# A transformer block on one TensorE queue: two weighings in a row, maxima further ahead, and the second batch's layer norm moved

## The chip, the cores and the metric

The kernel runs on one core of a Trainium2 chip. The metric is the device time of one execution in microseconds, the median of the runs shown. Five engines work side by side, each with its own queue of instructions in order: TensorE (PE), VectorE (DVE), ScalarE (ACT), GpSimd (POOL) and SyncE (SP, which only issues DMAs here). They meet through semaphores.

## What is computed

Input x has 4 batches of 512 tokens and 512 features, in float32. One transformer block: layer norm, attention with 16 heads of 32 features, the result added to x, a second layer norm, a gated feed-forward part with a 2-of-4 sparsification of its 2048 hidden values, and its result added too.

```python
x = x + attn(layernorm(x))            # q, k, v, o each: x W^T + b + 0.5 (x B^T) A^T, rank 16
attn = softmax(q k^T / sqrt(32)) v    # per head
h = silu(x wg) * (x wu)               # keep the 2 largest |h| of each 4
x = x + sparse(h) @ wd
```

## The kernel before, in words

Most products are computed in three float32r matmuls of high and low parts (`three`, L384 to L387): high x high, high x low, low x high. A float32 operand is rounded to its high part by ScalarE; VectorE subtracts to get the low part.

The attention part is a loop of 16 **slots** n, one for each group of four heads of each batch (n = 4b + slot). A slot has 16 **units** u. In unit u TensorE computes the scores of 128 keys for one head (L508: one matmul with 97 rows, three stacked products and a row that subtracts the row maximum), and ScalarE takes their exponential into `probs` (L942). Unit u is key tile u // 4, head u % 4. `probs` holds two key tiles. `scores` of unit u waits for the exponential of unit u - 2, for there are two score banks (L502).

Beside the scores TensorE does in each slot, at units written out by hand:
- **projections** for later slots (`windows`, L62): four windows of four units, in each of which one output (q, k, v or o, later up or gate) is made of 4 chunks of 3 matmuls. `PROJECT_AT` (L43) puts chunk 0 at the second unit of a window, chunk 1 at the third, 2 and 3 at the fourth. All go through bank 7 in turn; the next window's chunk 0 waits until the bank is free (`bank_free`, L389). For q and k that takes two steps at the next window's first unit (`leaving`, L80): ScalarE writes the high part (L841 and the line before it, recorded as L819), then VectorE the low part (`qk_lo`, L1066). v is copied by ScalarE alone, o is added by VectorE alone.
- **weighings** (`weigh`, L530): the exponentials of a key tile times v, for four heads at once in four column strips of 32 of bank 6, added over the four key tiles. It stands at units 4, 8, 12 and at unit 0 of the next slot. ScalarE's exponentials of key tile kt wait for the weighing of kt - 2 (L937), and ScalarE copies bank 6 away at unit 1 (`keep_o`).
- **ones-products** (`sums`, L544) at unit 4: the sums of the previous slot's exponentials, which GpSimd has added up over the key tiles (L801), in four column strips of bank 5. VectorE transposes them (`keep_sum`, L1095) and later takes the reciprocal.
- **maxima** (`maxima`, L511): plain q k products, each of 32 rows, for four heads in four row strips, into banks 2 to 5. VectorE reduces all four banks (`reduce`, L1073, 2.29 us). A slot needs four of these (t = 0 to 3); they stand at units 0, 6, 8 (9 in a batch's second slot) and 12 (`max_units`, L107), and belong to the next slot, the last one to the one after it.
- **transposed maxima** (`transpose_max`, L528) at the end of unit 11, once all four reductions are done. ScalarE copies the result at unit 12 and stores it into the score operand by a DMA.
- **transposes of the normalised x** for the next batch (`transpose_x`, L493), in the second slot of a batch: three at unit 3, one at unit 7, into banks 2 to 4. For the second batch they stand in slot 1 at units 8, 10, 12, 14, all into bank 7. ScalarE (`ln_hi`) and VectorE (`ln_lo`) read them out. The statistics (`x_stats`) of the second batch are VectorE's at units 2 and 3 of slot 0, its normalising at units 7 to 14 of slot 0.

Ahead of the loop stands a start in which the LoRA products are added to the weights, the first batch is normalised and transposed, and the first q, k and v are projected. TensorE's first instruction there is a LoRA product that waits for GpSimd's `lora_lo` (L573). Behind the loop stands the feed-forward part, which the change leaves alone.

## Time and profile before

| | us |
|---|---|
| median of 3 runs | 948.69 |
| lowest, highest | 944.54, 948.72 |
| the profiled execution | 949.43 |
| its span, first to last instruction | 947.5 |
| TensorE busy in the span | 923.3 (97%) |
| VectorE busy | 614.8 (65%) |
| ScalarE busy | 354.8 (37%) |
| GpSimd busy | 313.1 (33%) |
| mean granted TensorE clock | 0.993 |

Busy time is the union of an engine's instructions. A matmul's duration overlaps the next one's, so prices of matmuls are read from start to start. The granted clock is given as a share of 2.4 GHz; 0.5 is the lower of its two levels, 1.2 GHz. The attention part fills the first 425 us or so, the feed-forward part the rest.

### The profile page before, as it was taken

How to read it: one execution, taken by the hardware profiler on the slowest of the kernel's cores; microseconds unless marked ns; L12 is line 12 of the kernel's file. 1: busy time of each engine (PE TensorE's matmuls, PEld its weight loads, DVE VectorE, ACT ScalarE, POOL GpSimd, SP SyncE). 2: the span in 40 equal slices, each digit the busy share in tenths (PEclk: the TensorE clock that was granted, in tenths of full speed). 3: DMA queues.
4: the chain of work that ended last, by engine and by line, in shares of the span. 5: the costliest groups of instructions: out<-in, count | busy, mean ns of one | idle time of the engine just before them, and what ended most of it. 6: DMA issues, size and time to landing. Idle time of an engine off the chain costs nothing.

```text
span 947.5 us, 11963 instructions
## 1 busy us (share of the span) xinstructions
PE 923.3 (97%) x4416; PEld 671.4 (71%) x4416; DVE 614.8 (65%) x757; ACT 354.8 (37%) x577; POOL 313.1 (33%) x241
## 2 busy tenths in 40 slices
PE   4989899999999999999999999999999999999998
PEld 3655455655665566567888888888888888888886
DVE  6765777677767777877767555644765365557437
ACT  3335555555555555663322312213212213122120
POOL 4446777787778777882100000000000000000000
PEclk9979999999999999999999999999999999999999
DMA  6522423352336236701302101002010002010012
GB/s 255 115 64 67 112 68 90 89 157 68 90 90 156 68 90 178 223 4 42 111 1 71 64 1 44 1 1 78 12 45 1 0 24 66 1 45 23 23 44 89
DMA packets 27304, 65.66 MB, mean 69 GB/s; under 512 B 4720, under 2 KB 4976, under 8 KB 25456
## 3 DMA queue, kind: packets, MB, share of 16 engines
q1 hardware_dynamic: 26592, 64.25, 24.1%
q8 instruction: 36, 0.59, 0.3%
q10 hardware_dynamic: 656, 0.66, 0.2%
q14 instruction: 20, 0.16, 0.1%
HBM read 32.25 MB, written 7.34 MB: 42 GB/s over the span
## 4 chain that ended last, share of the span: by engine, by line
PE 93%; DVE 5%; ACT 1%; DMA 1%; issue 0%; POOL 0%; DVEq 0%; POOLq 0%
PE bank L385 16%; PE bank L386 15%; PE bank L387 15%; PE max_banks L385 9%; PE max_banks L386 9%; PE max_banks L387 9%; PE bank L508 7%; PE bank L540 6%; PE max_banks L522 3%; DVE neg_max L1073 2%; PE max_banks L554 1%; PE bank L488 1%; PE bank L496 1%; PE max_banks L496 1%; DMA lora_raw<-lora_in 1%
## 5 line engine op out<-in xcount | busy, mean ns | idle before, releaser
L942 ACT ACTIVATE probs<-bank 128x512 f32<-128x512 f32 x256 | 152.2, 596 | 115.0 <-PE bank L508 114.6
L801 POOL TENSOR_TENSOR p_sum<-p_sum,probs 128x512 f32<-128x512 f32 x128 | 175.0, 1392 | 13.8 <-ACT probs L942 12.7
L1073 DVE TENSOR_REDUCE neg_max<-max_banks 128x4 f32<-128x2048 f32 x64 | 146.6, 2291 | 34.7 <-PE max_banks L522 34.0
L801 POOL TENSOR_TENSOR p_sum<-probs 128x512 f32<-128x512 f32 x64 | 84.3, 1347 | 82.3 <-PE max_banks L554 72.0
L508 PE MATMUL bank<-stack 97*128 97x512 f32 x256 | 110.6, 433 | 0.1
L1251 DVE TENSOR_TENSOR h<-max_banks,silu 128x512 f32<-128x512 f32 x30 | 20.7, 691 | 92.4 <-PE max_banks L387 92.3
L818 ACT ACTIVATE hT_hi<-h 128x2048 fp32r<-128x2048 f32 x15 | 28.8, 1917 | 133.7 <-PE bank L387 85.1
L385 PE MATMUL bank<-xn2T_hi,gu_hi 128*128 128x512 f32 x192 | 74.8, 390 | 0.0
L385 PE MATMUL max_banks<-xn2T_hi,gu_hi 128*128 128x512 f32 x192 | 74.8, 390 | 0.0
L387 PE MATMUL max_banks<-xn2T_hi,gu_lo 128*128 128x512 f32 x192 | 74.7, 389 | 0.0
L387 PE MATMUL bank<-xn2T_hi,gu_lo 128*128 128x512 f32 x192 | 74.7, 389 | 0.0
L386 PE MATMUL bank<-xn2T_lo,gu_hi 128*128 128x512 f32 x192 | 74.7, 389 | 0.0
L386 PE MATMUL max_banks<-xn2T_lo,gu_hi 128*128 128x512 f32 x192 | 74.7, 389 | 0.0
L508 PEld LDWEIGHTS bank<-stack 97*128 97x128 f32 x256 | 48.4, 190 | 37.1 <-issue 14.0
L540 PE MATMUL bank<-probs,v_sb 128*32 128x512 f32 x512 | 68.2, 604 | 1.2 <-ACT probs L942 0.7
L974 ACT ACTIVATE silu<-max_banks 128x512 f32<-128x512 f32 x34 | 20.2, 597 | 122.4 <-PE max_banks L387 122.4
L1251 DVE TENSOR_TENSOR h<-bank,silu 128x512 f32<-128x512 f32 x30 | 20.6, 688 | 65.4 <-PE bank L387 65.3
L982 ACT ACTIVATE h_abs<-h 128x512 f32<-128x512 f32 x64 | 39.8, 626 | 42.5 <-DVE h L1251 42.5
L1297 DVE TENSOR_TENSOR hT_lo<-h,hT_hi 128x2048 fp32r<-128x2048 f32 x15 | 34.4, 2292 | 31.7 <-ACT hT_hi L818 31.7
L385 PE MATMUL max_banks<-dn_hi,hT_hi 128*128 128x512 f32 x120 | 47.1, 392 | 0.0
L387 PE MATMUL max_banks<-dn_hi,hT_lo 128*128 128x512 f32 x120 | 46.7, 390 | 0.0
L386 PE MATMUL max_banks<-dn_lo,hT_hi 128*128 128x512 f32 x120 | 46.7, 389 | 0.0
(173 smaller groups left out, 1955.3 us busy)
## 6 DMA issues: line engine op xcount, KB each, us to landing
stack<-qk_parts SPq DMA_DIRECT2D x192, 128.0 KB, 2.4
gu_raw<-w_gu_in SPq DMA_DIRECT2D x16, 512.0 KB, 3.6
x_in<-x_in SPq DMA_DIRECT2D x8, 512.0 KB, 5.3
x_res<-x_in SPq DMA_DIRECT2D x16, 256.0 KB, 3.0
dn_raw<-w_down_in SPq DMA_DIRECT2D x4, 1024.0 KB, 4.9
x_dram<-x_res SPq DMA_DIRECT2D x12, 256.0 KB, 2.4
x_in<-x_dram SPq DMA_DIRECT2D x6, 512.0 KB, 8.6
y<-x_dram SPq DMA_DIRECT2D x3, 1024.0 KB, 7.5
```

The source lines that it names most:

```text
L385: nc.tensor.matmul(dst, a_hi, b_hi, start=first, stop=False)
L386: nc.tensor.matmul(dst, a_hi, b_lo, start=False, stop=False)
L387: return nc.tensor.matmul(dst, a_lo, b_hi, start=False, stop=last)
L508: nc.tensor.matmul(ps_s[u % 2][:], held[0:STACK + 1, 1, j, kt * P:(kt + 1) * P], held[0:STACK + 1, 0, j, :], start=True, stop=True).then_i ...
L540: mm = nc.tensor.matmul(ps_o[j * HD:(j + 1) * HD, :], v_sb[:, kt, head * HD:(head + 1) * HD], probs[:, kt % 2, j, :], start=kt == 0, stop= ...
L801: nc.gpsimd.tensor_tensor(p_sum[:, j, :], a, probs[:, kt % 2, j, :], ALU.add)\
L818: return nc.scalar.activation(dst, src, ACT.Copy)
L942: nc.scalar.activation(probs[:, kt % 2, j, :], ps_s[u % 2][:], ACT.Exp, scale=SCALE)\
L982: nc.scalar.activation(h_abs[:, j, :], h[:, j, :], ACT.Abs).then_inc(abs_done, 1)
L1073: nc.vector.tensor_reduce(neg_max[:, n % 2, t:UNITS:TT], max_banks[:], AX.X, ALU.max, negate=True)\
L1251: nc.vector.tensor_tensor(h[:, j, :], src, silu[:, j % 2, :], ALU.mult).then_inc(h_ready, 1)
L1297: nc.vector.tensor_tensor(hT_lo[:], h[:], hT_hi[:].bitcast(F32), ALU.subtract).then_inc(hT_lo_done, 1)
```

## The change

TensorE: 16 matmuls of the identity with itself ahead of its first LoRA product. Weighings stand in pairs: key tiles 0 and 1 at unit 8, tiles 2 and 3 at unit 0 of the next slot. Ones-products go into bank 6, the weighings' bank, between the two. Maxima stand at units 0, 4, 8, 12 (0, 6, 10, 13 in a batch's second slot, others in slots 0 and 1) and belong to the next slot's t = 2, 3 and to the t = 0, 1 of the slot after it. The transposed maxima come at unit 7 (8 or 10 in some slots). The last window of a slot is projected at units 14 and 15, two chunks each. The order of windows in slots 0 to 2 differs, and slot 1 has a third projection, slot 2 one fewer. The transposes of the next batch's x stand in one block of sixteen, at unit 3, or unit 9 in slot 1, into banks 2 to 5. The second batch's statistics move to units 9 and 10 of slot 0, its normalising to slot 1; later batches are normalised at units 2, 5, 9, 10 of their first slot. The row of maxima is stored ahead of the exponential and not behind it. GpSimd's inverse deviation of the second batch comes one key tile later.

```diff
--- before.py
+++ after.py
@@ -40,22 +40,23 @@
-PROJECT_AT = {1: (0,), 2: (1,), 3: (2, 3)}
-MAX_T_UNIT = 11
+PROJECT_AT = {w * GH + u: chunks for w in range(KK - 1) for u, chunks in {1: (0,), 2: (1,), 3: (2, 3)}.items()}
+PROJECT_AT.update({UNITS - 2: (0, 1), UNITS - 1: (2, 3)})
 SUM_UNIT = 4
 RECIP_UNIT, NORM_UNIT = (6, 12, 6, 6), (7, 14, 7, 7)
 O_HI_AT = ({13: (1,)}, {}, {9: (2,), 13: (1,)}, {9: (1,)})
 O_LO_AT = ({14: (1,)}, {}, {10: (2,), 14: (1,)}, {10: (1,)})
 BN_AT, AGGR_AT = {2: (0,), 3: (1,), 14: (2, 3)}, 15
-NORMALISE_AT = {3: 0, 5: 1, 10: 2, UNITS + 2: 3}
-BN0_AT, AGGR0_AT, NORMALISE0_AT = {2: (0, 1), 3: (2, 3)}, 3, {7: (0,), 10: (1,), 11: (2,), 14: (3,)}
-LN_AT = {3: (0, 1, 2), 7: (3,)}
-LN_FIRST_AT = {8: 0, 10: 1, 12: 2, 14: 3}
+NORMALISE_AT = {2: 0, 5: 1, 9: 2, 10: 3}
+BN0_AT, AGGR0_AT, NORMALISE0_AT = {9: (0, 1), 10: (2, 3)}, 12, {1: 0, 3: 1, 5: 2, 7: 3}
+LN_UNIT, LN_FIRST_UNIT = 3, 9
 DN_HI_AT = (2, 4, 5, 6)
 UP_PART, GATE_PART = slice(1, 2), slice(0, 1)
 GU_LO_AT = {UNITS * n + u: what for n, u, what in (
     (NG - 3, 6, (0, UP_PART)), (NG - 3, 10, (1, UP_PART)), (NG - 2, 2, (2, UP_PART)), (NG - 2, 5, (0, GATE_PART)),
     (NG - 2, 8, (3, UP_PART)), (NG - 2, 11, (1, GATE_PART)), (NG - 1, 1, (2, GATE_PART)), (NG - 1, 5, (3, GATE_PART)))}
+WARM_UP = 16
 LN1_PE_AT = {8: 0, 10: 1, 12: 2, 14: 3}
@@ -66,8 +67,8 @@
             GROUPS * LAST + 3: tuple(("gate", j) for j in range(J))}.get(n, (None,) * 4)
     if b == 0 and slot < GROUPS - 1:
-        return ((("q", 2), ("v", 2), ("k", 2), ("v", 3)), (("q", 3), ("k", 3), None, None),
-                (("q", 4), ("k", 4), ("q", 5), ("k", 5)))[slot]
+        return ((("q", 2), ("k", 2), ("v", 2), ("v", 3)), (("q", 3), ("k", 3), None, ("q", 4)),
+                (("k", 4), ("q", 5), None, ("k", 5)))[slot]
     first = (("v", TT * b + 2), ("o", TT * (b - 1)), ("o", TT * (b - 1) + 2), ("v", TT * (b + 1)))[slot]
     if first[0] == "v" and first[1] >= NT:
         own = (None, None)
@@ -104,14 +105,19 @@
 PJ = bank_uses()
-def max_units(n):
-    return (0 if n else 2, 6, 9 if n % GROUPS == 1 else 8, 13 if n == 1 else 12)
-def maxima_at(n, u):
-    w = u // GH
-    return (n + 1, w + 1) if w < KK - 1 else (n + 2, 0)
+def maxima_units(n):
+    of = ((n + 1, 2), (n + 1, 3), (n + 2, 0), (n + 2, 1))
+    if n == 0:
+        return {1: (1, 1), 4: (1, 2), 7: (1, 3), 11: (2, 0), 14: (2, 1)}
+    if n == 1:
+        return dict(zip((0, 4, 12, 15), of))
+    return dict(zip((0, 6, 10, 13) if n % GROUPS == 1 else (0, 4, 8, 12), of))
+def max_t_unit(n):
+    return 10 if n == 0 else 8 if n > 1 and n % GROUPS == 1 else 7
 def block_kernel(nc, x, wqkvo, lora, bias_cols, bo_rows, w_gu, w_down, out):
@@ -192,7 +198,7 @@
         banks += [ctx.enter_context(nc.psum_tensor(f"bank{i}", [P, 512], F32)) for i in range(6, 8)]
         ps_s, ps_m, ps_o, ps_pj = banks[0:2], banks[2:6], banks[6], (banks[7], banks[6])
-        ps_maxT, ps_ln, ps_sum = ps_m[0], (ps_m[0], ps_m[1], ps_m[2], ps_m[1]), ps_m[3]
+        ps_maxT, ps_ln = ps_m[0], ps_m
         ps_lora = [[banks[i] for i in of] for of in ((0, 2, 0, 2), (1, 3, 4, 5), (0, 1, 0, 1), (0, 1, 0, 1))]
         ps_ln0 = (banks[4], banks[5], banks[7], banks[6])
         ps_gate0, ps_ln1, ps_sum_last = banks[2:6], banks[7], banks[7]
@@ -531,7 +537,8 @@
                 pe.wait_ge(exp_done, UNITS * n + GH * (kt + 1))
                 wait_free(pe, ("v", TT * (n // GROUPS) + kt))
                 if kt == 0 and n:
-                    pe.wait_ge(o_evac, n)
+                    pe.wait_ge(sum_kept, n)
                 if kt == 0 and n == 0:
                     wait_free(pe, ("v", 1))
@@ -543,13 +550,13 @@
             def sums(n):
                 pe.wait_ge(psum_added, ADDS * (n + 1))
-                dst = ps_sum
                 if n == NG - 1:
                     pe.wait_ge(ln_done, TT * (BATCHES + 2))
                     dst = ps_sum_last
-                elif n < NG - 2:
-                    pe.wait_ge(m_done, TT * (n + 2) + 2)
+                else:
+                    pe.wait_ge(o_evac, n + 1)
+                    dst = ps_o
                 for j in range(GH):
                     mm = nc.tensor.matmul(dst[j * HD:(j + 1) * HD, :], ones[:], p_sum[:, j, :], start=True, stop=True)
                 mm.then_inc(sum_ready, 1)
@@ -569,6 +576,10 @@
                 for term in range(3):
                     lora(m, c, term)
+            pe.wait_ge(consts_ready, 3)
+            for _ in range(WARM_UP):
+                nc.tensor.matmul(banks[6][:, 0:P], ident[:], ident[:], start=True, stop=True)
             pe.wait_ge(lora_lo_done, 1)
             for c in range(2):
@@ -618,37 +629,32 @@
                 b, slot = divmod(n, GROUPS)
                 for u in range(UNITS):
                     scores(n, u)
-                    if u % GH == 0 and (n or u):
-                        weigh(*((n, u // GH - 1) if u else (n - 1, KK - 1)))
+                    if u == 0 and n or u == UNITS // 2:
+                        for kt in range(2):
+                            weigh(*((n, kt) if u else (n - 1, 2 + kt)))
                     if u == SUM_UNIT and n:
                         sums(n - 1)
-                    if u in max_units(n):
-                        ahead, t = maxima_at(n, u)
+                    if u in maxima_units(n):
+                        ahead, t = maxima_units(n)[u]
+                        if n == 1 and t == 0 or slot == 1 and b and t == TT - 1:
+                            pe.wait_ge(ln_done, TT * (b + 2))
                         if ahead < NG:
-                            if slot == 1 and b and u // GH in (1, 2):
-                                pe.wait_ge(ln_done, TT * (b + 1) + 2 + u // GH)
-                            if u // GH == 1 and n:
-                                pe.wait_ge(sum_kept, n)
                             maxima(ahead, t)
-                    if slot == 1 and b and u == 2 * GH + 1 or n == 2 and u == 0:
+                    if slot == 1 and b and u == 2 * GH + 1:
                         pe.wait_ge(ln_done, TT * (b + 2))
                     key = windows(n)[u // GH]
-                    if key and u % GH in PROJECT_AT:
-                        for c in PROJECT_AT[u % GH]:
+                    if key and u in PROJECT_AT:
+                        for c in PROJECT_AT[u]:
                             project(key, c)
-                    if n == 1 and u in LN_FIRST_AT:
-                        t = LN_FIRST_AT[u]
-                        wait_free(pe, ("k", 3))
-                        if t:
-                            pe.wait_ge(ln_done, TT + t)
-                        transpose_x(1, t, ps_ln1)
-                    if slot == 1 and b and u in LN_AT:
-                        for t in LN_AT[u]:
-                            if n + 1 < NG:
-                                pe.wait_ge(m_done, TT * (n + 1) + 2 + u // GH)
+                    if n == 1 and u == LN_FIRST_UNIT or slot == 1 and b and u == LN_UNIT:
+                        if n == 1:
+                            pe.wait_ge(maxT_done, n + 2)
+                        else:
+                            pe.wait_ge(m_done, TT * (n + 1) + 3)
+                        for t in range(TT):
                             transpose_x(b + 1, t, ps_ln[t])
                     if n == NG - 1 and u in LN1_PE_AT:
                         t = LN1_PE_AT[u]
@@ -656,7 +662,7 @@
                         if t:
                             pe.wait_ge(ln_done, TT * (BATCHES + 1) + t)
                         transpose_x(BATCHES + 1, t, ps_ln1)
-                    if u == MAX_T_UNIT and n + 1 < NG:
+                    if u == max_t_unit(n) and n + 1 < NG:
                         transpose_max(n + 1)
             def gate_or_up(q, j, part):
@@ -713,6 +719,7 @@
                                    dn_hi[:, j, :], dn_lo[:, j, :], j == 0, j == J - 1)
                     mm.then_inc(down_ready, 1)
+            weigh(NG - 1, KK - 2)
             weigh(NG - 1, KK - 1)
             gate_up(1, 0)
             sums(NG - 1)
@@ -787,7 +794,7 @@
                     for t in range(2 * slot - 2, 2 * slot):
                         add_bias(b - 1, t)
                 for kt in range(1, KK):
-                    if n == 0 and kt == 2:
+                    if n == 0 and kt == KK - 1:
                         inverse_deviation(1)
                     for j in range(GH):
                         pool.wait_ge(exp_done, UNITS * n + GH * kt + j + 1)
@@ -930,8 +937,9 @@
                         keep_v(key[1])
                     elif key and key[0] == "up":
                         keep_up(key[1])
-                    if u == MAX_T_UNIT + 1 and n + 1 < NG:
+                    if u == max_t_unit(n) + 1 and n + 1 < NG:
                         max_row(n + 1)
+                        store_row(n + 1)
                     act.wait_ge(s_ready, UNITS * n + u + 1)
                     if j == 0 and (n or kt >= 2):
                         act.wait_ge(pv_done, KK * n + kt - 1)
@@ -943,15 +951,11 @@
                         .then_inc(exp_done, 1)
                     if u == 1 and n:
                         keep_o(n - 1)
-                    if u == MAX_T_UNIT + 1 and n + 1 < NG:
-                        store_row(n + 1)
                     for back in O_HI_AT[slot].get(u, ()):
                         if n >= back:
                             oT_hi_part(n - back)
-                    if n == 1 and u in LN_FIRST_AT:
-                        ln_hi(1, LN_FIRST_AT[u], ps_ln1)
-                    if slot == 1 and b and u in LN_AT:
-                        for t in LN_AT[u]:
+                    if n == 1 and u == LN_FIRST_UNIT or slot == 1 and b and u == LN_UNIT:
+                        for t in range(TT):
                             ln_hi(b + 1, t, ps_ln[t])
                     if n == GROUPS * LAST + 1 and u in (5, 9):
                         gu_hi_part(0, u // 8)
@@ -1092,7 +1096,7 @@
                 dve.wait_ge(sum_ready, n + 1)
                 if n:
                     dve.wait_ge(o_norm, n)
-                nc.vector.transpose(recip[:], (ps_sum_last if n == NG - 1 else ps_sum)[:]).then_inc(sum_kept, 1)
+                nc.vector.transpose(recip[:], (ps_sum_last if n == NG - 1 else ps_o)[:]).then_inc(sum_kept, 1)
             def reciprocal(n):
@@ -1182,22 +1186,17 @@
                 for u in range(UNITS):
                     key = leaving(n, u)
-                    if n == 1 and u - 1 in LN_FIRST_AT:
-                        ln_lo(1, LN_FIRST_AT[u - 1], ps_ln1)
-                    if slot == 1 and b and u == 8:
-                        ln_lo(b + 1, TT - 1, ps_ln[TT - 1])
                     if key and key[0] in ("q", "k"):
                         qk_lo(key)
                     elif key and key[0] == "o":
                         add_o(b - 1, key[1] % TT)
-                    if slot == 1 and b and u == 4:
-                        for t in range(TT - 1):
+                    if n == 1 and u == LN_FIRST_UNIT + 1 or slot == 1 and b and u == LN_UNIT + 1:
+                        for t in range(TT):
                             ln_lo(b + 1, t, ps_ln[t])
                     if u == SUM_UNIT and n:
                         keep_sum(n - 1)
-                    if u in max_units(n):
-                        ahead, t = maxima_at(n, u)
+                    if u in maxima_units(n):
+                        ahead, t = maxima_units(n)[u]
                         if ahead < NG:
                             reduce(ahead, t)
                     if u == RECIP_UNIT[slot] and n:
@@ -1214,11 +1213,10 @@
                             x_stats(layer, t, x_in[:, t, :])
                         if u == (AGGR_AT if n else AGGR0_AT):
                             aggregate(layer)
-                    if n == 0:
-                        for t in NORMALISE0_AT.get(u, ()):
-                            normalise(1, t)
-                    if b and UNITS * slot + u in NORMALISE_AT:
-                        normalise(b + 1, NORMALISE_AT[UNITS * slot + u])
+                    if n == 1 and u in NORMALISE0_AT:
+                        normalise(1, NORMALISE0_AT[u])
+                    if slot == 0 and b and u in NORMALISE_AT:
+                        normalise(b + 1, NORMALISE_AT[u])
                     if UNITS * n + u in GU_LO_AT:
                         gu_lo_part(0, *GU_LO_AT[UNITS * n + u])
                     if n == GROUPS * LAST + 2:
```

## Rows read from the trace of the kernel before

**Rows 1.** The page's busy times.

```profile
PE 923.3 (97%) x4416; PEld 671.4 (71%) x4416; DVE 614.8 (65%) x757; ACT 354.8 (37%) x577; POOL 313.1 (33%) x241
```

**Rows 2.** Busy time by stretch: TensorE, weight loads, VectorE, ScalarE, GpSimd, granted clock, DMA share, GB/s.

```profile
50.40:78.70 28.30, 25.45 (x110) 15.78 (x106) 19.64 (x20) 11.39 (x21) 17.21 (x14) 0.82 0.09 35
...
78.70:102.00 23.30, 20.05 (x115) 10.47 (x113) 13.43 (x12) 13.49 (x25) 14.61 (x13) 1.00 0.30 69
...
124.80:424.80 300.00, 298.76 (x1613) 179.13 (x1612) 223.83 (x221) 170.09 (x305) 229.06 (x171) 1.00 0.42 108
...
22.93:26.50 3.57, 3.57 (x9) 2.83 (x10) 3.16 (x5) 1.80 (x3) 0.00 (x0) 0.54 0.00 0
...
50.40:53.90 3.50, 3.50 (x15) 2.02 (x11) 2.29 (x1) 1.85 (x4) 2.05 (x2) 0.52 0.69 274
...
60.96:67.60 6.64, 6.64 (x17) 4.58 (x18) 2.29 (x1) 1.19 (x2) 2.40 (x2) 0.50 0.01 2
```

**Rows 3.** Waits of TensorE, whole span: engine, line, releaser, total, times, longest.

```profile
PE bank L385 <- DVE qk_parts L1066: 2.9, 1, 2.9
...
PE max_banks L528 <- DVE neg_max L1073: 1.3, 1, 1.3
```

**Rows 4.** Timeline of the start: start us, duration us, engine, line, operation.

```profile
1.17 0.29 POOL L744 TENSOR_SCALAR_AFFINE_SELECT ident<-ident 128x128 f32<-128x128 f32 x1
...
7.27 2.34 POOL L768 TENSOR_TENSOR lora_lo<-lora_raw,lora_hi 128x1024 fp32r<-128x1024 f32 x1 [5.81 <-ACT lora_hi L823]
...
9.66 0.79 PE L488 MATMUL bank<-lora_hi 16*128 16x512 f32 x2 [9.66 <-POOL lora_lo L768]
...
11.11 0.63 PE L488 MATMUL max_banks<-lora_hi 16*128 16x512 f32 x2
...
17.78 0.69 DVE L1058 TENSOR_TENSOR xnT_lo<-bank,xnT_hi 128x512 fp32r<-128x512 f32 x1 [0.58 <-ACT xnT_hi L818]
```

**Rows 5.** Timeline, TensorE, slots 2 and 3.

```profile
107.57 0.39 PE L508 MATMUL bank<-stack 97*128 97x512 f32 x1
...
107.89 1.07 PE L540 MATMUL bank<-probs,v_sb 128*32 128x512 f32 x8
...
108.77 1.04 PE L554 MATMUL max_banks<-p_sum,ones 128*32 128x512 f32 x8
...
109.75 0.50 PE L508 MATMUL bank<-stack 97*128 97x512 f32 x1
...
110.08 0.40 PE L385 MATMUL bank<-xnT_hi,w_hi_k 128*128 128x512 f32 x1
...
110.32 0.40 PE L386 MATMUL bank<-xnT_lo,w_hi_k 128*128 128x512 f32 x1
...
114.30 1.06 PE L540 MATMUL bank<-probs,v_sb 128*32 128x512 f32 x8
...
115.29 0.51 PE L522 MATMUL max_banks<-qk_parts 32*128 32x512 f32 x4
...
115.73 0.50 PE L508 MATMUL bank<-stack 97*128 97x512 f32 x1
...
116.30 0.50 PE L385 MATMUL bank<-xnT_hi,w_hi_q 128*128 128x512 f32 x1
```

**Rows 6.** Timeline, VectorE, slot 0.

```profile
50.51 2.29 DVE L1073 TENSOR_REDUCE neg_max<-max_banks 128x4 f32<-128x2048 f32 x1 [0.61 <-PE max_banks L522]
...
56.20 2.46 DVE L1036 BATCH_NORM_STATS2 stats<-x_in 128x6 f32<-128x512 f32 x4
```

**Rows 7.** Timeline, slot 1: the chain of a bank.

```profile
90.98 0.39 PE L508 MATMUL bank<-stack 97*128 97x512 f32 x1
...
91.18 0.69 ACT L819 ACTIVATE qk_parts<-bank,bias 128x512 fp32r<-128x512 f32 x1 [0.77 <-PE bank L387]
...
91.91 0.75 DVE L1066 SCALAR_TENSOR_TENSOR qk_parts<-bank,bias,qk_parts 128x512 fp32r<-128x512 f32 x1 [0.91 <-ACT qk_parts L819]
...
92.71 0.66 PE L496 MATMUL bank<-ident,x_in 128*128 128x128 f32 x4 [0.34 <-DVE qk_parts L1066]
```

## The prediction

> **What bounds the kernel now.** I read the page's busy times first: TensorE 923.3 us of a span of 947.5 [rows 1]. A busy TensorE need not be an unstoppable one, so next came the busy time by stretch. From 124.8 to 424.8 us TensorE lacks 1.24 us of 300, while VectorE and GpSimd are each busy some 75% and ScalarE 57%; in slots 0 and 1 it lacks 2.85 and 3.25 us, and in slot 0 the granted clock averages 0.82, with two stretches at its lower level, half speed [rows 2]. The list of waits says which ones they were [rows 3]. So the attention part is TensorE's own instruction stream, and the change, which touches no instruction behind it but the last weighing, can be worth three things: fewer changes of shape in that stream, the waits and the slow clock of the first 105 us, and whatever new wait it makes. I count start to start, because the durations of pipelined matmuls overlap.
>
> **Prices.** A score or projection matmul is followed by the next after 0.23 us (110.08 to 110.32). Ahead of narrow work the score takes 0.32 (107.57 to 107.89); weighing to ones-products is 0.88; those to the next score 0.98; weighing to maxima 0.99; maxima to the next score 0.44; and the score behind a narrow block 0.33 to 0.34 [rows 5]. A block that holds a weighing or a ones-product thus costs, over its contents, 0.09 going in, 0.11 at the change after the last such piece, and 0.11 on the way out: 0.31. A block of maxima alone costs 0.20. Two weighings in a row are not in the trace; I price the first of them like the weighing in front of ones-products, 0.88. The other end is 0.99, as before maxima.
>
> **Blocks.** Before, a usual slot has five blocks: weighing+maxima, weighing+sums, maxima, weighing+maxima, weighing+maxima. After, it has four: two weighings+maxima, sums+maxima, two weighings+maxima, maxima. Over the 16 slots and the last weighing I count 64 blocks with a weighing or sums and 21 of maxima alone before, and 47 and 25 after. That is 17 x 0.31 - 4 x 0.20 = 4.5 us less. If two weighings in a row cost 0.99, 32 pairs take 3.5 us of it back; the lower end is 1.0.
>
> Both kinds of change show the same price in the trace. The Trainium skill ("TensorEngine Tiling (Array Packing)", section Tiling Modes) states that changing the tiling mode, not only the tile, drains TensorE. "TensorE: Matmul & The Clock Gate", section Part 2, puts a drain at about 128 cycles; by that estimate two drains a block, 0.107 us, the line would be 1.8 us instead of 4.5, which speaks against much of the change. The rows decide here.
>
> **Layer-norm transposes.** In slots 5, 9 and 13 twelve of them stand as one block and four more come four units later; in slot 1 there are four blocks of four. Sixteen in one block spare six ways in and out. No row prices one by itself: between 0 and the 0.20 of a maxima block [rows 5]; I take 0.13, nearer to the latter, in all 0.8 us. The small waits around the split block in slots 5, 9, 13 go with it: 0.4. ScalarE then copies four banks in a row (4 x 0.60) before exponential 4; the score that needs it comes 4.2 us after the transposes begin and the exponential ends at 3.6, so I cost that at nothing; if the cover fails it costs some 0.6 in each of three slots.
>
> **Start.** Sixteen matmuls of a 128x128 operand are put ahead of everything, once GpSimd has built the identity (1.17 + 0.29). TensorE had stood until 9.66, released by GpSimd's lora_lo (7.27 + 2.34) [rows 4]. One such matmul is a quarter of a weighing's columns, so 0.22 us at full and 0.44 at half clock: done by 8.5, before anything waits. The first LoRA products last 0.63 us (11.11) where full-clock ones of 512 columns last 0.40 (110.08) [rows 4, 5]; so I read half clock there, up to 16.5. If the clock is up at 9.66, these products and the transposes, 6.8 us, shrink to less than 4, and VectorE's chain (normalise, add LoRA, low parts) closes its idling, 0.58 us before the last xnT_lo at 17.78 [rows 4] and 0.17 before that: it and what follows come 0.8 earlier. The fourth q chunk starts at 22.93 and from there TensorE is nearly full. I take 0.9; between 0 and 2.6, the upper end if the slow stretch from 22.93 to 26.5 goes too (3.6 us, half of it lost) [rows 2].
>
> The clock rose in this trace only with TensorE at work since 9.66 [rows 4]. The Trainium skill ("TensorE: Matmul & The Clock Gate", Part 1) says that activity releases the throttle and idling restores it. The warm-up ends over 1 us before 9.66; by that page's other half the clock could be down again and the term 0.
>
> **Slots 0 to 2.** Slot 0 loses 7.7 us against its own work: the wait for q2's low part, 2.85 us [rows 3], because VectorE does the second batch's statistics (56.20, 2.46 us) ahead of it [rows 6], and the slow clock from 50.4 to 53.9 and from 60.96 to 67.6 [rows 2], half of 10.1 us, 4.9 with its fringes. The statistics now stand at units 9 and 10, so the wait and the slow clock behind it go. New ones appear. Maxima at unit 1 wait for the reduction of the previous ones, 50.51 + 2.29 = 52.80 [rows 6], where TensorE would be at 51.3: 1.5. Projection of k2 at unit 5 waits for q2's low part with only one maxima block as cover: 0.6. Maxima at unit 11 wait for the row maximum to be copied (0.3), and at units 12 and 13 nothing covers the exponential (0.9). Some 2 us is lost to a slow clock still. That is 5.3: a gain of 2.4. Ends: 6.0 if no slow clock is left, -1 if it stays as it was.
>
> Slot 1's four separate transposes wait in turn on ScalarE and VectorE; with a wait for v_sb and the one of 1.3 for the transposed maxima [rows 3] it stands still 3.25 us [rows 2], and with what is stretched beside them loses 3.6. After: the weighing pair gives v_sb time, and the sixteen transposes leave one wait, ScalarE's four copies before exponential 10: 1.5. Gain 2.1. In slot 2, units 9 to 12 have no projection any more and run at exponential speed: 0.9 new, 0.4 gone. Together the three slots gain 4.1 besides their blocks.
>
> **Slots 3 to 15.** Slots 2 and 3 of each batch waited at unit 9 for the bank (115.73 to 116.30 where 0.34 is usual) [rows 5]: five times 0.17 to 0.24 and once 0.64 from slot 3 on. Two weighings and maxima stand ahead of it now, 2.6 us: 1.7 gone. But the fourth window starts at unit 14 with little ahead of it. The chain of a bank, from the score behind the last projection: ScalarE starts 0.20 later (90.98 to 91.18), 0.69 long, VectorE's low part 0.75, TensorE 0.05 after that: 1.73 us [rows 7]; and the exponential of the same unit is queued behind the copy, at 1.39. Score, maxima, score, score take 1.34. So 0.39 is new in slots 4, 5, 6, 8, 9, 10 and 12, 0.25 where a v or up window leaves (3, 7, 11, 13) and 0.9 in slot 14, which has no maxima there: 4.6 us lost. The low end is 0 (the statistics and weights of VectorE have no say there), the high end 1.29 a slot, the one that slot 1 shows [rows 3]. Behind the waiting projection stand the scores of units 14 and 15 and so the exponentials and GpSimd's additions; with these at 75% they have room.
>
> Sums in the weighed bank wait for ScalarE's copy of it at unit 1, some 2 us done by unit 4; the weighing at unit 8 waits for VectorE's transposition of the sums (0.72), over by then. Maxima earlier cost nothing of themselves. SP's and ScalarE's DMAs keep their order, and the row store goes ahead of exponential 8 instead of behind exponential 12: 0.
>
> **Sum.** 4.5 + 0.8 + 0.4 + 0.9 + 4.1 + 1.7 - 4.6 = 7.8 us. The profiled execution took 949.43 (span 947.5), 0.7 over the median of 948.69; so 941.6 against its own time, 940.9 against the median. I say 941.3.
>
> **Rivals.**
> A. The slow clock stays. Of what I gain, 3.3 us behind the 2.85 wait and the 0.9 of the start hang on the clock; slot 0 is left with new waits near 0.5 to 1.5 us, which speaks for it. Against it, idles of 0.3 to 1.3 us between 92 and 102 did not lower it (1.00 from 78.7 to 102) [rows 2]. Then 941.3 + 4.2 = 945.5.
> B. The pairs save nothing: 3.5 back, 944.8. For it: both write one bank. Against: projections into one bank follow each other in 0.23.
> C. Slower: the transposed maxima, now at the end of unit 7, become the wait of every slot. Their reduction starts only after keep_sum (0.72), so it ends 3.2 us after the maxima at unit 4 begin; TensorE arrives at 4.0. If VectorE's other work (reciprocal, normalising, low parts) eats the 0.8 and brings the wait of 1.3 [rows 3] in 13 slots, that is 16.9 more: 958. It decides from 0.6 us a slot on. Against: today's spacing of three units is the same and waits in slot 1 alone.
> D. The new wait at unit 14 doesn't show (scores and exponentials slip ahead) and the clock stays up: 4.6 + 2 more, 934.7.
>
> **Chances.** Forecast 0.50, A 0.17, B 0.13, C 0.06, D 0.14. Half a per cent, 4.7 us, is what a measurement here tells from no change: faster means below 944.0. The forecast and D carry it mostly, A and B fall just outside: faster 0.64, same 0.28, slower 0.08. The forecast's own range, from the ends of its clock and wait terms, is 937 to 945; with A, B and most of D 935 to 947.5.
>
> **What would show it.** Weighing to weighing 0.88, not 0.99; a slot of 22.6 to 22.8 us in the middle as before; 0.3 to 0.4 us of extra time ahead of the projection at unit 14; no wait of 2.9 us in slot 0 and a granted clock over 0.9 there; slots 1 and 2 together nearly 3 us shorter; TensorE at work by 2 us and xnT_lo's last part before 17.2. Wrong: a wait on neg_max in every slot, or slot 0 with a clock near 0.8.

## The result, and the profile after

The changed kernel takes 943.54 us (median of 20 runs, 943.01 to 944.86). The kernel before, run beside it as often, takes 947.43 (944.44 to 949.41); the three runs shown ahead of the prediction had a median of 948.69. The ratio is 0.9962, with a 95% interval of 0.9953 to 0.9970: 0.38% faster, 3.6 us by the ratio. The prediction said 941.3. Its range of 935 to 947.5 holds the time, but it put 0.64 on a gain of over half a per cent, and the gain is under that: the medians are 3.9 us apart, about half of the 7.4 that 948.69 less 941.3 makes. That the time lies so near owes something to the width of the range and to misses of opposite sign.

The profiled execution took 943.17, with a span of 941.2. Against the profile of before that is 6.3 us less, where the sum said 7.8. So two questions stand: the sum missed 1.5 us between two profiles, and the medians are only 3.9 us apart where the profiles are 6.3 apart.

In the changed kernel the lines have other numbers: scores are L514, weighings L547, maxima L528, the transposed maxima L534, projections L391 to L393. (L528 was the transposed maxima before.)

The page of the changed kernel, busy times and granted clock in 40 slices of the span:

```profile
PE 921.7 (98%) x4448; PEld 676.9 (72%) x4448; DVE 615.1 (65%) x757; ACT 355.7 (38%) x577; POOL 313.8 (33%) x241
...
PEclk8989999999999999999999999999999999999999
```

TensorE's busy time is down by 1.6 us and its idle from 24.2 to 19.5. But the 16 matmuls (5.5 us) fill a stretch at the start in which it had stood idle. Without them its other work takes 7.1 us less, and its other idle is 0.8 us longer. So the gain lies in the work itself, which has fewer changes of shape and ran at another clock in places, and not in fewer waits. TensorE's waits, whole span (engine, line, releaser, total, times, longest):

```profile
PE bank L514 <- ACT probs L950: 5.2, 13, 0.9
PE max_banks L528 <- DVE neg_max L1077: 2.6, 5, 1.8
PE bank L494 <- POOL lora_lo L775: 2.4, 1, 2.4
...
PE bank L391 <- DVE qk_parts L1070: 0.5, 1, 0.5
```

The wait of 2.9 on qk_parts and the one of 1.3 for the transposed maxima [rows 3] are gone: the latter's line doesn't wait at all any more. In their place scores (L514) wait 13 times for an exponential, and the maxima of slot 0 once for 1.8 us.

The pair, slot 3, unit 8, TensorE (start us, duration us, line, operation):

```profile
131.01 0.48 PE L514 MATMUL bank<-stack 97*128 97x512 f32 x1
131.42 1.92 PE L547 MATMUL bank<-probs,v_sb 128*32 128x512 f32 x16
133.28 0.51 PE L528 MATMUL max_banks<-qk_parts 32*128 32x512 f32 x4
133.71 0.50 PE L514 MATMUL bank<-stack 97*128 97x512 f32 x1
134.05 0.40 PE L391 MATMUL bank<-w_hi_v,xnT_hi 128*128 128x512 f32 x1
```

Two weighings hold TensorE 1.86 us (131.42 to 133.28), where the prices from [rows 5] made 0.88 + 0.99 = 1.87. The projection behind them, which waited in the slots of [rows 5], starts 0.34 after the score.

Slot 4, units 12 to 14, the new wait:

```profile
159.81 0.39 PE L514 MATMUL bank<-stack 97*128 97x512 f32 x1
160.01 0.69 ACT L826 ACTIVATE qk_parts<-bank,bias 128x512 fp32r<-128x512 f32 x1 [0.78 <-PE bank L393]
160.13 0.50 PE L528 MATMUL max_banks<-qk_parts 32*128 32x512 f32 x4
160.56 0.50 PE L514 MATMUL bank<-stack 97*128 97x512 f32 x1
160.60 1.10 ACT L950 ACTIVATE probs<-bank 128x512 f32<-128x512 f32 x2
160.73 0.75 DVE L1070 SCALAR_TENSOR_TENSOR qk_parts<-bank,bias,qk_parts 128x512 fp32r<-128x512 f32 x1 [0.20 <-ACT qk_parts L826]
161.24 0.50 PE L514 MATMUL bank<-stack 97*128 97x512 f32 x1 [0.18 <-ACT probs L950]
161.57 0.47 PE L391 MATMUL bank<-xnT_hi,w_hi_k 128*128 128x512 f32 x1
```

The score of unit 14 comes 0.68 after that of unit 13, not 0.34: 0.34 lost (forecast 0.39). The bracket says 0.18, because a matmul's modelled end covers part of it. In slots 3, 7 and 11 it is 0.24 (forecast 0.25), in slot 14 it is 0.87 (forecast 0.9). The size fits, but where q leaves the wait stands elsewhere than forecast. The 0.39 was to come at the projection, behind VectorE's low part. Here the score of unit 14 waits, for the exponential of unit 12, which ScalarE runs behind its copy of the bank. Once that score is through, the low part (160.73 + 0.75 = 161.48) is ready, and the projection at 161.57 doesn't wait.

### The profile page after: what moved, and what is told of

Its sections match the earlier page's. It is cut to its first block, busy times and chain, and to the rows that moved or that the text cites. A ratio compares the mean times of both kernels' runs of the same rounds, so it can differ in the third digit from the quotient of the medians.

```text
span 941.2 us, 12001 instructions
## 1 busy us (share of the span) xinstructions
PE 921.7 (98%) x4448; PEld 676.9 (72%) x4448; DVE 615.1 (65%) x757; ACT 355.7 (38%) x577; POOL 313.8 (33%) x241
## 4 chain that ended last, share of the span: by engine, by line
PE 85%; POOL 6%; DVE 4%; issue 3%; ACT 1%; DMA 1%; POOLq 0%; ACTq 0%; DVEq 0%
PE bank L391 14%; PE bank L392 14%; PE bank L393 14%; PE max_banks L391 9%; PE max_banks L393 9%; PE max_banks L392 9%; POOL p_sum L808 6%; PE bank L514 5%; PE bank L547 5%; PE max_banks L528 2%; PE bank L561 2%; DVE neg_max L1077 1%; ACT probs L950 1%; PE bank L494 1%; PE bank L502 1%
## 5 line engine op out<-in xcount | busy, mean ns | idle before, releaser
L808 POOL TENSOR_TENSOR p_sum<-p_sum,probs 128x512 f32<-128x512 f32 x128 | 172.7, 1379 | 17.0 <-ACT probs L950 16.7
L514 PE MATMUL bank<-stack 97*128 97x512 f32 x256 | 109.0, 433 | 5.5 <-ACT probs L950 5.2
L808 POOL TENSOR_TENSOR p_sum<-probs 128x512 f32<-128x512 f32 x64 | 87.9, 1397 | 73.8 <-PE bank L561 50.8
L514 PEld LDWEIGHTS bank<-stack 97*128 97x128 f32 x256 | 48.0, 189 | 37.5 <-issue 14.6
L391 PE MATMUL bank<-xn2T_hi,gu_hi 128*128 128x512 f32 x192 | 74.8, 390 | 0.0
L391 PE MATMUL max_banks<-xn2T_hi,gu_hi 128*128 128x512 f32 x192 | 74.8, 390 | 0.0
L393 PE MATMUL max_banks<-xn2T_hi,gu_lo 128*128 128x512 f32 x192 | 74.7, 389 | 0.0
L393 PE MATMUL bank<-xn2T_hi,gu_lo 128*128 128x512 f32 x192 | 74.7, 389 | 0.0
L547 PE MATMUL bank<-probs,v_sb 128*32 128x512 f32 x512 | 61.6, 598 | 0.0
L391 PE MATMUL max_banks<-dn_hi,hT_hi 128*128 128x512 f32 x120 | 47.0, 392 | 0.0
L393 PE MATMUL max_banks<-dn_hi,hT_lo 128*128 128x512 f32 x120 | 46.7, 389 | 0.0
```

Source lines behind the costliest of these rows:

```text
L391: nc.tensor.matmul(dst, a_hi, b_hi, start=first, stop=False)
L393: return nc.tensor.matmul(dst, a_lo, b_hi, start=False, stop=last)
L514: nc.tensor.matmul(ps_s[u % 2][:], held[0:STACK + 1, 1, j, kt * P:(kt + 1) * P], held[0:STACK + 1, 0, j, :], start=True, stop=True).then_i ...
L547: mm = nc.tensor.matmul(ps_o[j * HD:(j + 1) * HD, :], v_sb[:, kt, head * HD:(head + 1) * HD], probs[:, kt % 2, j, :], start=kt == 0, stop= ...
L808: nc.gpsimd.tensor_tensor(p_sum[:, j, :], a, probs[:, kt % 2, j, :], ALU.add)\
```

## The experiments

**What does the kernel before do from run to run?** Most of its 20 times fall in groups near 944.5, 947.5 and 949. Two more profiles of it, unchanged:

> The kernel before, profiled once more. Theory: the 20 times of the kernel before spread over 5 us (944.4 to 949.4) because TensorE's granted clock falls in some executions and not in others, at the idles of the start and of slot 0. Then this profile, if its time is near 944.5, shows fewer than the three half-clock stretches of the first profile (22.9 to 26.5, 50.4 to 53.9, 60.96 to 67.6), the same waits, and the same 22.6 to 22.9 us a slot from slot 2 on; a time near 949 shows the same three. Rival: the spread comes from the feed-forward part or the end; then slots 0 to 2 take the same time and the difference lies behind 430 us.

> The kernel before, one more profile. As for the first: a time near 944.5 shows fewer half-clock stretches before 70 us; a time near 947 to 949 shows more of them; the slots from 2 on take the same time in all.

They took 949.41 and 944.48. The first, TensorE and VectorE in slot 0:

```profile
54.49 2.46 DVE L1036 BATCH_NORM_STATS2 stats<-x_in 128x6 f32<-128x512 f32 x4
56.99 0.38 DVE L1045 BATCH_NORM_AGGREGATE mv<-stats 128x2 f32<-128x6 f32 x4
57.41 1.16 DVE L1048 TENSOR_SCALAR var_eps<-mv 128x4 f32<-128x4 f32 x1
58.48 0.74 DVE L1066 SCALAR_TENSOR_TENSOR qk_parts<-bank,bias,qk_parts 128x512 fp32r<-128x512 f32 x1
...
59.28 0.79 PE L385 MATMUL bank<-w_hi_v,xnT_hi 128*128 128x512 f32 x1 [2.85 <-DVE qk_parts L1066]
```

The second, the same place, with the busy time of two stretches (TensorE, weight loads, VectorE, ScalarE, GpSimd, granted clock, DMA share, GB/s):

```profile
54.24 2.46 DVE L1036 BATCH_NORM_STATS2 stats<-x_in 128x6 f32<-128x512 f32 x4
...
57.15 0.17 DVE L1048 TENSOR_SCALAR var_eps<-mv 128x4 f32<-128x4 f32 x1
57.30 0.75 DVE L1066 SCALAR_TENSOR_TENSOR qk_parts<-bank,bias,qk_parts 128x512 fp32r<-128x512 f32 x1
...
57.75 0.49 PE L508 MATMUL bank<-stack 97*128 97x512 f32 x1
58.11 0.50 PE L385 MATMUL bank<-w_hi_v,xnT_hi 128*128 128x512 f32 x1
...
50.40:58.00 7.60, 7.26 (x26) 4.13 (x24) 6.54 (x12) 2.37 (x4) 0.46 (x2) 0.60 0.12 50
58.00:120.00 62.00, 57.91 (x310) 33.31 (x310) 43.25 (x36) 34.37 (x62) 46.26 (x36) 1.00 0.28 69
```

Here the clock is mostly at its lower level from 50.4 to 58 (0.60). TensorE comes to the projection of unit 5, v's, so late that VectorE has the low part ready, and nothing waits; nor does the clock fall behind it. In the 949.41 profile (and the first one) TensorE gets there at full clock, stands 2.85 us, and does the next stretch at the lower level. Slot 0, from its first score to that of slot 1, takes 24.8 us in the 944.48 execution and 28.3 in the first profile. From slot 3 to slot 15 the three profiles agree: 23.17 us a slot, from ones-product to ones-product. So the wait of [rows 3] is not a property of the kernel before but of some of its executions. The rival, a spread in the feed-forward part, falls.

**The wait alone.**

```diff
-BN0_AT, AGGR0_AT, NORMALISE0_AT = {2: (0, 1), 3: (2, 3)}, 3, ...
+BN0_AT, AGGR0_AT, NORMALISE0_AT = {5: (0, 1), 6: (2, 3)}, 6, ...
```

> The kernel before with the second batch's statistics at units 5 and 6 of slot 0, behind the low part of q2, not at 2 and 3. Theory: the 2.85 us wait for that low part, which only some executions of the kernel before show (those that reach unit 5 at full clock), goes, and with it the half-clock stretch behind it: the times stay near 944.5, without those of 947 to 949; median 944 to 945.5. Rival: the slow clock of slot 0 comes by itself, and the spread of 944.4 to 949.9 stays.

945.31 us (943.72 to 948.12, 12 runs) beside 948.93 (944.32 to 949.75, 17 runs); ratio 0.9973, 0.9958 to 0.9988. The profiled execution (945.15), ScalarE's copy done and VectorE free:

```profile
56.94 0.75 DVE L1066 SCALAR_TENSOR_TENSOR qk_parts<-bank,bias,qk_parts 128x512 fp32r<-128x512 f32 x1 [1.05 <-ACT qk_parts L819]
57.34 0.51 PE L508 MATMUL bank<-stack 97*128 97x512 f32 x1
57.75 0.50 PE L385 MATMUL bank<-w_hi_v,xnT_hi 128*128 128x512 f32 x1
```

This execution starts like the first profile: its first score is at 50.13 us (50.39 there), mostly at the lower clock until 54 (granted 0.56). TensorE then reaches unit 5 at full clock, as it does in the two executions with the 2.85 us wait, and doesn't wait; nor does the clock fall behind it (1.00 from 54 to 74.3). Slot 0 takes 24.2 us, not 28.3. So the statistics ahead of the low part made the wait. Of waits on qk_parts 0.2 us is left in its list, and a new one of 1.24 stands in slot 0 ahead of the transposed maxima. By the ratios this one line brings 0.27% where the whole change brought 0.38%; the two intervals overlap. The part of the theory that said nothing near 947 to 949 would be left is wrong: two of the 12 times are 948.1, and no profile shows what those two waited for.

**The same edit, undone in the changed kernel.** `BN0_AT` back at units 2 and 3, aggregation at 3.

> The changed kernel with the second batch's statistics back at units 2 and 3 of slot 0. Theory: the low part of q2 is behind them on VectorE again, so the projection at unit 5 waits 2 to 3 us instead of 0.5, and the clock stays low or falls again behind it: 2 to 5.5 us slower than the changed kernel, 945.5 to 949, with a spread of several us from run to run. Rival: the later reduction at unit 4 and the wait at unit 1 have given VectorE the time, and it costs under 0.5.

943.40 (943.19 to 944.78, 4 runs): the rival. In its profile the statistics and the aggregation end at 57.04, VectorE then idles 1.06 us until ScalarE has the high part, and the projection at unit 5 waits 0.47, exactly as without the edit. So in the changed kernel the move of the statistics is not what keeps the long wait away. TensorE comes to unit 5 later there, by the 1.8 us wait at unit 1 and by the lower clock behind it; which of the two would do alone was not tried.

**The 16 matmuls.**

> The kernel before with only the 16 matmuls of the identity put ahead of the first LoRA product. Theory: they don't shorten the start's chain, which goes from VectorE to ScalarE and back, by more than 0.2 us, but shift where the clock falls, and spare the stretch at 22.9: 1 to 2 us faster than before. Rival, from the prediction: the last xnT_lo comes 0.8 earlier. Second rival: no change in the time (within 0.5 us).

> The changed kernel without the 16 matmuls of the identity. Theory: the start is that of the kernel before, with a half-clock stretch near 22.9 again: 1 to 2 us slower than the changed kernel, so 944.5 to 945.5. Rival: the 16 matmuls are worth nothing and it takes 943.5.

Put alone into the kernel before: 947.18 (12 runs), ratio 0.9995, 0.9979 to 1.001. No change, the second rival. In its profile the last xnT_lo begins at 17.61 us (before 17.78), where the prediction had it 0.8 earlier. Left out of the changed kernel: 944.73 (943.48 to 946.81, 8 runs), 1.2 above it, where the two spreads overlap; the theory said 1 to 2. Its first score comes at 50.37 us instead of 48.41. But three executions without the 16 matmuls and with an unchanged start reached it at 50.39, 49.22 and 48.76, so one pair of profiles shows no shorter chain. Over all profiles of both kernels and their variants, the first score comes at 48.34 to 50.43 us with the 16 matmuls (eight profiles, six of them under 49.2) and at 48.76 to 50.39 without (five, one under 49.2). That leans towards a gain at the start and doesn't show one. The last xnT_lo begins at 17.37 (before 17.78 [rows 4]), and 0.23 of those 0.41 were there already when x arrived (5.66 against 5.89).

**The maxima of slot 0.** `{1: (1, 1), 4: ...}` becomes `{2: (1, 1), 4: ...}`.

> The changed kernel with the first maxima of slot 0 at unit 2 instead of 1. Theory: they wait for the reduction of the ones before (1.81 us in the changed kernel's profile); one projection chunk and one score more ahead of them hide 0.9 to 1.2 us of it, and the idle that is left is too short to bring the clock down, which spares up to 2 us more: 940.5 to 942.6. Rival: the clock falls all the same and the reductions of the next maxima move with it; then 942.5 or no gain.

942.20 (940.14 to 945.0, 6 runs). The changed kernel waits here as this row shows (timeline of TensorE), with the granted clock of what follows behind it:

```profile
50.94 0.80 PE L528 MATMUL max_banks<-qk_parts 32*128 32x512 f32 x4 [1.81 <-DVE neg_max L1077]
...
50.90:56.40 5.50, 5.46 (x15) 4.06 (x16) 2.29 (x1) 1.19 (x2) 0.00 (x0) 0.51 0.04 11
```

In the profile of the edited kernel the longest wait on neg_max is 0.2, and slot 0 takes 24.0 us instead of 26.8. That execution still took 944.13: its first score came 2.0 us later, at 50.43, and slot 2 took 22.8 us instead of 21.3, with a granted clock of 0.79 from 112 to 120 us. The gain of 1.3 by the medians is that of the first theory; the width of the six times leaves it uncertain.

**The price of a block.** Each pair is split: the second weighing stands one unit later.

```diff
-if u == 0 and n or u == UNITS // 2:
-    for kt in range(2):
-        weigh(*((n, kt) if u else (n - 1, 2 + kt)))
+if u in (0, 1) and n or u in (UNITS // 2, UNITS // 2 + 1):
+    kt = u % 2
+    weigh(*((n, kt) if u > 1 else (n - 1, 2 + kt)))
```

> The changed kernel with each of its 31 pairs of weighings inside the slots split: the second stands one unit later, behind one more score. Nothing else differs. Theory: a narrow block with a weighing costs 0.31 us over its contents, so 31 more blocks cost 9.6 us: 953.1, and a weighing next to a weighing is read as 0.86 and one by itself as 0.98 to 1.0. Rival: the changes of shape overlap with other waits or are worth only a drain (0.107 us a block): 3.3 us, 946.9.

953.19 (952.60 to 954.26), 9.65 above the changed kernel: 0.31 for each of 31 blocks. The weighing that stands alone, in the split kernel's timeline:

```profile
135.98 0.50 PE L514 MATMUL bank<-stack 97*128 97x512 f32 x1
136.41 1.06 PE L547 MATMUL bank<-probs,v_sb 128*32 128x512 f32 x8
137.41 0.50 PE L391 MATMUL bank<-w_hi_v,xnT_hi 128*128 128x512 f32 x1
```

**The fourth window one unit earlier.** All four windows as before, chunks at 13, 14 and 15.

> The changed kernel with the fourth window projected at units 13, 14 and 15 (chunks 0, 1, 2 and 3) as before, not 14 and 15. Theory: the chain of the bank (ScalarE 0.69, VectorE 0.75, in all 1.73 us from the score of unit 12) sets the start of that projection either way; at unit 13 one score less stands ahead of it, so each of about 11 slots loses 0.2 to 0.3 us more: 945.5 to 947, with waits of 0.6 before the projection. Rival: ScalarE's exponential and not the bank sets it; then an earlier projection fills the gap and the kernel is 1 to 3 us faster, 940.5 to 942.5.

942.46 (942.28 to 946.08, 4 runs), by the median 1.1 faster than the changed kernel, which is the rival's range. Neither theory holds as a whole; the timeline has both, slot 3 and slot 4:

```profile
140.52 0.51 PE L527 MATMUL max_banks<-qk_parts 32*128 32x512 f32 x4
140.96 0.50 PE L513 MATMUL bank<-stack 97*128 97x512 f32 x1
141.29 0.40 PE L390 MATMUL bank<-w_hi_v,xnT_hi 128*128 128x512 f32 x1
...
163.12 0.50 PE L513 MATMUL bank<-stack 97*128 97x512 f32 x1
164.10 0.50 PE L390 MATMUL bank<-xnT_hi,w_hi_k 128*128 128x512 f32 x1 [0.48 <-DVE qk_parts L1069]
```

Where a v window leaves, ScalarE alone frees the bank and the projection at unit 13 doesn't wait at all (0.33 behind the score): the wait at unit 14 was of the placement's own making there. Where q leaves, the projection comes 0.98 behind the score, 0.64 too late: it begins 1.73 us behind the score of unit 12, just as the prediction's chain of ScalarE and VectorE says. Over slots 3 to 15 the two placements are equal (23.08 us a slot in both), so the 1.1 us doesn't come from there; four times, one of them 946.08, don't make it certain.

**A version from this.** The fourth window starts at 13 where the third isn't q or k, at 14 elsewhere; slot 2, whose third window is empty, gets a chunk at each of units 10 to 13. Of the edit, the places:

```diff
...
+if n == 2:
+    last = {10: (0,), 11: (1,), 12: (2,), 13: (3,)}
+elif first[2] and first[2][0] in "qk":
+    last = {14: (0, 1), 15: (2, 3)}
+else:
+    last = {13: (0,), 14: (1,), 15: (2, 3)}
...
```

> The changed kernel with the fourth window projected at unit 13 on where the third window isn't q or k (slots 1, 3, 7, 11, 13, 14, 15), at 14 and 15 elsewhere, and in slot 2 one chunk each at units 10 to 13. Theory, from the runs before: a v window frees the bank so early that the projection at unit 13 doesn't wait (0.6 us in each of slots 3, 7, 11, some 0.4 in 13 and 14), and slot 2's chunks fill the 2 us that scores wait there for exponentials: 3 to 5 us faster than the changed kernel, 938.5 to 940.5. Rival: the slots' length is set by ScalarE and GpSimd further on, and it gains under 1 us.

> The same and, besides, the first maxima of slot 0 at unit 2 instead of 1. Theory: 1.0 to 1.5 us on top, 937 to 939.5. Rival: nothing on top.

940.86 (940.43 to 942.28, 6 runs) and, with the maxima of slot 0 at unit 2, 938.71 (937.81 to 939.71, 6 runs), beside 948.93 of the kernel before. Ratios 0.9927 (0.9909 to 0.9946) and 0.9902 (0.9881 to 0.9923). The slots from 3 on fall from 23.08 to 22.94 us. The first gained 2.7 us, just under the 3 to 5 of its forecast, the maxima 2.1 on top, over the 1.0 to 1.5 of theirs. The scores' waits for exponentials in the second, to be held against 5.2 above:

```profile
PE bank L527 <- ACT probs L961: 3.1, 9, 0.9
```

## Why the prediction was right or wrong

The parts of the sum beside what the profiles show, in us of gain. The stretches end at the first scores of slots 0, 1 and 3; the forecasts of the slots have their blocks and transposes counted in.

| stretch | forecast | against the 949.43 profile | against the 944.48 profile |
|---|---|---|---|
| start | 0.9 | 2.0 | 0.4 |
| slot 0 | 2.4 | 1.5 | -2.0 |
| slots 1 and 2 | 2.8 | 2.2 | 2.2 |
| slot 3 to the end | 1.6 | 0.7 | 0.7 |

One piece of work has changed its stretch: the changed kernel has one weighing less and one set of maxima more in slot 0, and the opposite behind slot 3. By the prices of 0.88 and 0.44 that is 0.44 us, so on equal work slot 0 gained 1.1 (and not 1.5), and slot 3 to the end gained 1.1 (and not 0.7).

**Blocks, 4.5 us: right**, in the price (0.31, read from rows and met by the split), in the pair's length, and in the count: the two traces have 17 fewer blocks with a weighing or sums and 4 more of maxima alone. Rival B, and the shorter drain of the Trainium skill ("TensorE: Matmul & The Clock Gate", section Part 2), which made 3.3 us of the split, are both out: it took 9.65. (For its own sum the prediction made 1.8 us of that drain; with the four blocks added it is 13 x 0.107 = 1.4.)

**Slots 3 to 15: sizes nearly right, one releaser wrong.** From slot 3's first score to the end the profiles differ by 0.66 us (822.40 to 821.74), on equal work by 1.1. Forecast: 1.6. The waits at unit 9 went as said but for slot 14's, where the first projection still waits (0.29 on x_res). The new ones at unit 14 came to within 0.05 us of what was priced. But in the slots where q leaves, the prediction let the bank's low part end last, at the projection, and the trace has the exponential of unit 12, at the score. The bank's chain itself is right: it shows, with its 1.73 us, once the projection stands at unit 13. Where the rest of the missing half microsecond went stays open.

**Slots 1 and 2: 2.8 us forecast, 2.2 measured** (first score of slot 1 to first score of slot 3: 46.4 before, 44.3 after). Twelve projection matmuls, 12 x 0.23 = 2.8 us, have moved from slot 2 to slot 1. With them taken out slot 1 gained 2.4, and slot 2 lost 0.2. The forecast has 0.2 lost in slot 2 as well (0.9 of new waits, 0.4 gone, one block of 0.31 less), but by two misses that cancel, which is luck: the new waits on exponentials were mis-sized, and so was what went, for the kernel before also had a wait of 0.70 at slot 2's first weighing. The shortfall of 0.6 thus lies in slot 1; which of its terms was too high stays open. (The terms of slots 0 to 2 add up to 4.0, not 4.1.) The new waits of slot 2, for which I put 0.9:

```profile
112.65 0.73 PE L514 MATMUL bank<-stack 97*128 97x512 f32 x2
113.68 0.71 ACT L826 ACTIVATE oT_hi<-o_raw,bias 128x512 fp32r<-128x512 f32 x1
113.84 0.50 PE L514 MATMUL bank<-stack 97*128 97x512 f32 x1 [0.45 <-ACT probs L950]
114.30 1.77 ACT L950 ACTIVATE probs<-bank 128x512 f32<-128x512 f32 x3
114.93 0.50 PE L514 MATMUL bank<-stack 97*128 97x512 f32 x1 [0.60 <-ACT probs L950]
115.36 0.51 PE L528 MATMUL max_banks<-qk_parts 32*128 32x512 f32 x4
115.81 0.82 PE L514 MATMUL bank<-stack 97*128 97x512 f32 x2
```

Start to start the second, third and fourth of these scores stand 0.85 and 1.09 apart, where two scores in a row take 0.23: 1.5 us in all. Two score banks make each score wait for the exponential before last, and between two exponentials ScalarE makes a high part of the attention output here (0.71 us), which "exponential speed" left out. These waits can cost more than themselves: in the profile of the kernel with the maxima at unit 2 the granted clock falls behind them, and the same slot takes 22.8 us, not 21.3.

**Slot 0: the step that failed.** "Slot 0 loses 7.7 us against its own work" was read off one execution and taken for the kernel. A third profile of the same code, at 944.48, has no 2.85 us wait and no slow clock behind it, and a slot 0 of 24.8 us against the changed kernel's 26.8. Against that execution the start and the first three slots together gain 0.6 us. The medians mix both kinds on the side of before, and hence differ by 3.9 and not by 6.3. The changed kernel's own times lie within 1.9 us. The new losses of slot 0 came near, somewhat high: maxima at unit 1 1.81 (forecast 1.5), unit 5 0.63 (0.6), unit 11 0.37 (0.3), units 12 and 13 0.88 (0.9), and half of the 5.5 us at the lower clock behind the first, 2.7 (2): 6.4 where the prediction had 5.3. The other signs that it named: slot 0's granted clock is 0.87, not over 0.9, and the last xnT_lo begins at 17.37, not before 17.2.

**Start: 0.9 forecast, none shown.** The mechanism is wrong. The 0.58 us idle ahead of the last xnT_lo remains in the changed kernel: VectorE waits there for ScalarE, which copies the fourth transpose (16.76) behind a high part of k's weights (16.22) that itself waits for VectorE. TensorE has ended that transpose by 16.2 us before and by 15.1 in the changed kernel, so its speed has no part there. The profiled 2.0 us came from a slow stretch that lay elsewhere; the experiments find no more than 1.2 us, within the spread. The Trainium skill ("TensorE: Matmul & The Clock Gate", Part 1) describes a clock that activity releases and idling takes back. The changed kernel shows both: behind the 16 matmuls its first LoRA products follow each other at 0.23 us, at full clock, and behind idles of 2.4 and 0.6 us its transposes at 13.22 and projections at 19.5 are at the lower level again.

**Rival A**, a slow clock that stays, holds in part. In slot 0 the clock is at its lower level behind the new wait at unit 1 (granted 0.51 from 50.9 to 56.4), and behind that it is up; the slot's mean is 0.87, before 0.82. **Rival C**, the wait for transposed maxima: no such wait in any slot. **D's** condition isn't met either: the waits at unit 14 are all there.

## What to carry to other kernels

A profile is one execution: where the granted clock falls at some idles and not at others, take two or three profiles of the kernel before, and count only waits that all of them show. The price of changing the array's shape, read start to start, carried over to 0.01 us; narrow work next to narrow work is worth its 0.31 us only if it isn't taken from the places where it hid a chain of ScalarE and VectorE. Look for the windows whose release is short and give those the early start.

## What had not been expected of the hardware

Slower was faster: in the kernel before, the profiled execution whose clock was low from 50 to 58 us finished 5 us earlier than the two others, 3.5 of them earned in slot 0 (24.8 against 28.3); it missed the 2.85 us idle, behind which the first profile ran at the lower level for 6.6 us more [rows 2]. And the same VectorE instruction of 128x4 elements took 0.17 us in one profile and 1.16 in another (1.13 in the first), where GpSimd was adding at the time; in the short case it was idle.
